# Attention block in the Fourier domain: image norming moved to ScalarE, score products shared with GpSimd, spectra fetched by batch

**Trace summary.** How to read it: one execution, slowest core, us unless ns; L and a number is a source line. 1 busy time by engine, 2 the same in 40 slices (tenths; PEclk the granted TensorE clock), 3 DMA queues, 4 the chain that set the end, 5 groups by cost and what they waited for, 6 DMA issues and landing times. The chain is left out here.

```text
span 1135.7 us, 36579 instructions
## 1 busy us (share of the span) xinstructions
PE 812.6 (72%) x16050; PEld 586.2 (52%) x16050; DVE 734.2 (65%) x1435; ACT 385.4 (34%) x850; POOL 331.6 (29%) x236
## 2 busy tenths in 40 slices
PE   0596057458999994699990599946777766776797
PEld 0464023212222221677770499836677666766686
DVE  5899869847888878555556799954544455553123
ACT  0253033202222225455553366622333333332121
POOL 0022010038999990011110000033443334442000
PEclk9998569859999997899995699968888888888899
DMA  9574160038455540333412376478999999999487
GB/s 359 119 188 97 38 162 1 0 108 327 161 192 171 176 130 0 92 91 95 152 20 81 89 193 180 137 158 193 267 270 272 265 263 264 264 265 222 140 246 218
DMA packets 270382, 189.36 MB, mean 167 GB/s; under 512 B 29060, under 2 KB 259173, under 8 KB 269221
## 3 DMA queue, kind: packets, MB, share of 16 engines
q1 hardware_dynamic: 189763, 131.47, 42.4%
q10 hardware_dynamic: 75426, 44.17, 16.1%
q0 software_dynamic: 5120, 12.75, 4.5%
HBM read 154.45 MB, written 33.07 MB: 165 GB/s over the span
## 5 line engine op out<-in xcount | busy, mean ns | idle before, releaser
L1929 PE MATMUL po<-pa,room 128*32 128x16 f32 x8320 | 146.7, 220 | 85.1 <-DMA room<-_L_conv_weight_imag_dram 58.2
L948 POOL TENSOR_TENSOR q<-wb,xb 128x1536 f32<-128x1536 f32 (+1 forms) x51 | 170.5, 3366 | 101.8 <-DMA wb<-wv 92.6
L1929 PEld LDWEIGHTS po<-pa,room 128*32 128x32 f32 x8320 | 144.2, 162 | 92.9 <-issue 81.6
L1018 DVE TENSOR_TENSOR q<-pw,xb 128x1536 f32<-128x1536 f32 (+1 forms) x85 | 140.7, 1703 | 26.0 <-PE acc L988 15.3
L988 PE MATMUL acc<-q,pt 128*32 128x384 f32 (+1 forms) x1088 | 105.0, 499 | 17.5 <-DVE q L1018 17.4
L2070 DVE TENSOR_TENSOR osl<-po,neg 128x128 f32<-128x128 f32 x64 | 18.4, 287 | 150.7 <-ACT neg L2003 150.7
L1882 POOL DMA_DIRECT2D os_<-osl x64 | 45.3, 713 | 183.8 <-DVE osl L2081 175.5
L1872 POOL COPY cols<-y 128x512 f32<-128x512 f32 x32 | 38.1, 1191 | 151.4 <-POOLq L1636 145.8
L1916 PE MATMUL px<-wbat,cols 128*32 128x130 f32 x2176 | 76.9, 295 | 4.1 <-DVE wbat L2041 3.0
L2003 ACT ACTIVATE neg<-po 128x272 f32<-128x272 f32 x32 | 12.7, 397 | 197.4 <-issue 182.3
L988 PEld LDWEIGHTS acc<-q,pt 128*32 128x32 f32 x1088 | 27.9, 110 | 93.1 <-issue 57.3
(11 more groups left out here) (326 smaller groups left out, 1528.5 us busy)
## 6 DMA issues: line engine op xcount, KB each, us to landing
room<-_L_conv_weight_real_dram ACTq DMA_DIRECT2D x32, 520.0 KB, 9.7
room<-_L_conv_weight_imag_dram ACTq DMA_DIRECT2D x32, 520.0 KB, 12.6
room<-_L_conv_weight_real_dram SPq DMA_DIRECT2D x32, 520.0 KB, 7.0
room<-_L_conv_weight_imag_dram SPq DMA_DIRECT2D x32, 520.0 KB, 10.4
xb<-xns SPq DMA_DIRECT2D x64, 192.0 KB, 3.1
wb<-wv SPq DMA_DIRECT2D x16, 576.0 KB, 5.9
yall<-in_x_dram SPq DMA_DIRECT2D x4, 2048.0 KB, 14.7
xd<-in_x_dram SPq DMA_DIRECT2D x16, 512.0 KB, 4.7
```

The lines of the kernel that those rows point to most:

```text
L948: nc.gpsimd.tensor_tensor(q2[:, t % 2, :, :, 0:m], bc(weights(blk, n), 2, NB), spectra(blk), ALU.mult).then_inc(s_qp, 1)
L1018: V.tensor_tensor(q1[:, t % 2, :, :, 0:m], bc(pw[t % 4][:, 0:3 * m].rearrange("p (r m) -> p r m", r=3), 2, NB), spectra(blk), ALU.mult).th ...
L1929: e = nc.tensor.matmul(po[u][32 * g:32 * g + 32, 512 * q + 16 * m:512 * q + 16 * m + 16], wsl[u][:, :, q * KWF + KWF - 1 - kw], xsl[u][:, ...
```

**Timings so far.**

| what | value |
|---|---|
| timed runs, median | 1137.1 us |
| profiled execution, time / span | 1137.38 us / 1135.7 us |
| TensorE, VectorE, ScalarE, GpSimd busy | 812.6, 734.2, 385.4, 331.6 us |
| mean granted TensorE clock | 0.88 |
| 90 to 110 us: TensorE, VectorE busy, clock | 14.17, 19.83 us, 0.91 |
| 110 to 130 us: TensorE, VectorE busy, clock | 0.00, 19.83 us, 0.50 |
| 160 to 190 us: TensorE, VectorE busy, clock | 25.64, 28.84 us, 0.98 |
| 190 to 220 us: TensorE, VectorE busy, clock | 18.78, 27.30 us, 0.98 |

**Reference program.**

```python
xa = _gn(x).reshape(B * T, 1, H, W)           # group: 4 columns, over all rows and images of a batch
xn = _inorm(xa, norm1_w, norm1_b)             # alpha * xa + beta per image
k = _fno_layer(xn, Kcw, Ksw, 64, 64)          # spectral products with 32 x 17 modes, plus skip
q = _fno_layer(xn, Qcw, Qsw, 64, 64)
v = _fno_layer(xn, Vcw, Vsw, 128, 128)
scores = einsum('bntk,bnsk->bnts', q, k) / sqrt(64 * 64)   # 32 heads, 32 x 32 per batch
p_attn = softmax(scores)
av = einsum('bnts,bnsk->bntk', p_attn, v)
p = _fno_layer(av, Pcw, Psw, 128, 128)
a = _inorm(p + xa, attn_w, attn_b)
...
```

**Modification.**

- Stage one: VectorE's eight passes over `xa` go; ScalarE norms one group of four columns (128 x 512) at a time, two after the copies of each group of images.
- The spectra are fetched into `room` by batch, in stage one, as soon as the batch is stored (batches 0 and 3 after the value weights, whose work space batch 0 lands in).
- The value weights are stored to `wv` in stage two, after the scaled spectra.
- Score products: VectorE makes heads 0 to 10 of each 16 and reads the chunk from PSUM; GpSimd makes heads 11 to 15 from the copy in SBUF. The transposed chunks get a third PSUM buffer.

```diff
@@ stage one, sync queue @@
+                def spectra_back(b):
+                    for q in s_xs:
+                        sp.wait_ge(q, 16 * (GPB // 2) * (b + 1))
+                    sp.dma_start(room[32 * b:32 * b + 32, 0:2 * M2], xs[32 * b:32 * b + 32].rearrange("i m k -> i (m k)")).then_inc(s_xt, 16)
+                for b in range(1, NB - 1):
+                    spectra_back(b)
                 sp.wait_ge(s_wt, 1)
-                full, rest = (NBLK - 1) * MB, KH
-                for n, k in enumerate(POOL_K):
...
-                sp.wait_ge(s_wv, 16 * (2 + 4 * NPL))
+                spectra_back(0)
+                spectra_back(NB - 1)
+                sp.wait_ge(s_wv, 16)
@@ stage one, scalar @@
+                xg = xa.rearrange("p (h g q) -> p g h q", g=NG, q=4)
+
+                def normalise(n):
+                    act.activation(xg[:, n], xg[:, n], ACT.Identity, scale=gs[:, 2, n:n + 1], bias=gs[:, 3, n:n + 1]).then_inc(s_xa, 1)
+
+                act.wait_ge(s_rw, 1)
...
                         act.activation(yb[:, u % 2, 0, :, 0:1], yb[:, u % 2, 0, :, 0:1],
                                        ACT.Identity, bias=rt[:, 1, b:b + 1]).then_inc(s_e1, 1)
+                        for j in range(2):
+                            normalise(2 * g + j)
                         if u:
                             copy_w(b, u - 1)
...
                 copy_w(NB - 1, GPB - 1)
+                act.wait_ge(s_xa, NG)
@@ stage one, vector @@
-                xg = xa.rearrange("p (h w) -> p h w", w=WW)
-                for i in range(4):
-                    q = xg[:, 32 * i:32 * i + 32, :]
-                    ch.link(V.tensor_tensor(q, q, bc(rw[:, 0, :], 1, 32), ALU.mult))
-                    ch.link(V.tensor_tensor(q, q, bc(rw[:, 1, :], 1, 32), ALU.add))
@@ stage two @@
-            tp = [pb(f"tp{i}", [128, 512]) for i in range(2)]
+            tp = [pb(f"tp{i}", [128, 512]) for i in range(3)]
...
-            pny = pb("pny", [128, 512])
+            pny = tp[2][:, NI:2 * NI]
...
+            NDV = 11
+
+            def columns_of(k, v):
+                return tp[k % 2 if v == 0 else 2][:, 0:NI]
@@ stage two, sync queue @@
-                sp.dma_start(xt.rearrange("p w r h -> p (w r h)"), xs.rearrange("i m k -> i (m k)")).then_inc(s_xt, 16)
...
...
+                sp.dma_start(wvn[NHD:2 * NHD].rearrange("n r w h -> n (r w h)"), wvn[0:NHD].rearrange("n r w h -> n (r w h)")).then_inc(s_wvs, 16)
+                for n, k in enumerate(POOL_K):
...
                 sp.wait_ge(s_xns, 16 * 9)
+                sp.wait_ge(s_wvs, 16 * (1 + 4 * NPL))
@@ stage two, gpsimd @@
+                for j in range(NZ):
+                    k, half = j // 2, j % 2
+                    pool.wait_ge(s_rc, 2 * k + 1)
+                    wait(pool, s_zu, j - 1)
+                    w = gt[:, k, 16 * half + NDV:16 * half + 16]
+                    xx = xrm[:, 0, k, :].rearrange("p (b s) -> p b s", b=NB)
+                    nc.gpsimd.tensor_tensor(z[:, j % 2, :, NDV:16], bc(bc(w, 1, NB), 3, NT), bc(xx, 2, 16 - NDV), ALU.mult).then_inc(s_zg, 1)
@@ stage two, tensor @@
                 def region(k):
                     for v in range(2):
                         wait(pe, s_rc, 2 * k + v - 1)
-                        nc.tensor.transpose(tp[v][:, 0:NI], ...
+                        if v == 0:
+                            wait(pe, s_z, 2 * k - 2)
+                        nc.tensor.transpose(columns_of(k, v), ...
...
                     pe.wait_ge(s_z, j + 1)
+                    pe.wait_ge(s_zg, j + 1)
@@ stage two, vector @@
-                    w = gt[:, k, 16 * half:16 * half + 16]
-                    xx = xrm[:, 0, k, :].rearrange("p (b s) -> p b s", b=NB)
-                    V.tensor_tensor(z[:, j % 2], bc(bc(w, 1, NB), 3, NT), bc(xx, 2, 16), ALU.mult).then_inc(s_z, 1)
+                    w = gt[:, k, 16 * half:16 * half + NDV]
+                    xx = columns_of(k, 0).rearrange("p (b s) -> p b s", b=NB)
+                    V.tensor_tensor(z[:, j % 2, :, 0:NDV], bc(bc(w, 1, NB), 3, NT), bc(xx, 2, NDV), ALU.mult).then_inc(s_z, 1)
```

More of the change, by code:

```diff
@@ L275, in build @@
         s_x4, s_m0 = sem("p4_spectra_loaded"), sem("m0_weights_loaded")
+        s_xt = sem("spectrum_loaded")
         crossing = (s_x4, s_m0)
@@ L346, in build @@
             s_wt = sem("value_weights_ready")
+            s_xa = sem("image_columns_normed")
             s_mst, s_mtp, s_mtr = sem("conv_weights_loaded"), sem("conv_weights_transposed"), sem("conv_weights_copied")
-            s_wv = sem("value_weights_stored")
+            s_wv = sem("conv_weight_planes_stored")
             root = Root(sem("p1_root_asked"), sem("p1_root_given"))
@@ L367, in _ @@
                 sp.dma_start(mpl.rearrange("m (z k h) -> k (m z) h", z=2, k=KW), mtr.rearrange("w m r h -> w (m r) h")).then_inc(s_wv, 16)
-                sp.wait_ge(s_wt, 1)
-                full, rest = (NBLK - 1) * MB, KH
-                sp.dma_start(wvn[NHD:2 * NHD].rearrange("n r w h -> n (r w h)"), wvn[0:NHD].rearrange("n r w h -> n (r w h)")).then_inc(s_wv, 16)
-                for n, k in enumerate(POOL_K):
[L372 to L376, removed]
-                sp.wait_ge(s_wv, 16 * (2 + 4 * NPL))
+                def spectra_back(b):
[4 more added lines that the diff above has]
+                    spectra_back(b)
+                sp.wait_ge(s_wt, 1)
+                spectra_back(0)
+                spectra_back(NB - 1)
+                sp.wait_ge(s_wv, 16)
             @block.gpsimd
@@ L644, in build @@
             psc = pb("psc", [128, 1024])
-            pny = pb("pny", [128, 512])
-            s_xt = sem("spectrum_loaded")
+            pny = tp[2][:, NI:2 * NI]
+            s_wvs = sem("value_weights_stored")
             s_wg = sem("gram_weights_loaded")
@@ L663, in build @@
             s_rc = sem("region_chunk_copied")
-            s_z = sem("score_products_ready")
+            s_z, s_zg = sem("score_products_ready"), sem("gpsimd_score_products_ready")
             s_zu = sem("score_products_used")
@@ L700, in _ @@
                 sp.dma_start(tail[:, 0], xsum[:, KW - 1, :]).then_inc(s_xns, 16)
+                full, rest = (NBLK - 1) * MB, KH
+                sp.dma_start(wvn[NHD:2 * NHD].rearrange("n r w h -> n (r w h)"), wvn[0:NHD].rearrange("n r w h -> n (r w h)")).then_inc(s_wvs, 16)
+                for n, k in enumerate(POOL_K):
+                    heads = wvn[PB * k:PB * k + PB].rearrange("n r w h -> n r (w h)")
+                    for r in range(3):
+                        sp.dma_start(wv[:, 0:3 * NPL * full].rearrange("j (q n r m) -> j q n r m", q=NBLK - 1, n=NPL, r=3)[:, :, n, r],
+                                     heads[:, r, 0:full].rearrange("j (q m) -> j q m", m=MB)).then_inc(s_wvs, 16)
+                    sp.dma_start(wv[:, 3 * NPL * full:].rearrange("j (n r m) -> j n r m", n=NPL, r=3)[:, n], heads[:, :, full:]).then_inc(s_wvs, 16)
                 sp.wait_ge(s_xns, 16 * 9)
+                sp.wait_ge(s_wvs, 16 * (1 + 4 * NPL))
             @block.gpsimd
@@ L707, in _ @@
                 nc.gpsimd.tensor_tensor(xsum[:, :, :], xt[:, :, 0, :], xt[:, :, 1, :], ALU.add).then_inc(s_sum, 1)
+                for j in range(NZ):
[5 more added lines that the diff above has]
+                    nc.gpsimd.tensor_tensor(z[:, j % 2, :, NDV:16], bc(bc(w, 1, NB), 3, NT), bc(xx, 2, 16 - NDV), ALU.mult).then_inc(s_zg, 1)
             @block.scalar
             def _(act):
-                act.wait_ge(s_xt, 16)
+                act.wait_ge(s_xt, 16 * NB)
                 act.activation(xt[:, RW:KW], xt[:, RW:KW], ACT.Copy, scale=v1("alpha")).then_inc(s_xh, 1)
@@ L721, in region @@
                         act.wait_ge(s_r, i + 1)
-                        act.activation(xrm[:, v, k, :], tp[v][:, 0:NI], ACT.Copy).then_inc(s_rc, 1)
+                        act.activation(xrm[:, v, k, :], columns_of(k, v), ACT.Copy).then_inc(s_rc, 1)
                 def gram_copies(kw):
@@ L731, in gram_copies @@
                         act.wait_ge(s_ny, 1)
-                        act.activation(xg[:, kw % 2, 1, :], pny[:, 0:NI], ACT.Copy).then_inc(s_tw, 1)
+                        act.activation(xg[:, kw % 2, 1, :], pny, ACT.Copy).then_inc(s_tw, 1)
                 region(0)
@@ L748, in region @@
                         wait(pe, s_rc, 2 * k + v - 1)
-                        nc.tensor.transpose(tp[v][:, 0:NI], xr[:, v, 4 * k:4 * k + 4].rearrange("p c h -> p (c h)"), ident[:, :]).then_inc(s_r, 1)
+                        if v == 0:
+                            wait(pe, s_z, 2 * k - 2)
+                        nc.tensor.transpose(columns_of(k, v), xr[:, v, 4 * k:4 * k + 4].rearrange("p c h -> p (c h)"), ident[:, :]).then_inc(s_r, 1)
                 def gram_transpose(kw):
@@ L759, in gram_step @@
                     if kw == KW - 1:
-                        nc.tensor.matmul(pny[:, 0:NI], ny[:, :], xg[:, kw % 2, 0, :], start=True, stop=True).then_inc(s_ny, 1)
```

(3 more changed lines are left out.)

**After the run.** Change in run time: -3.7%.

The changed kernel takes 1094.61 us (median of 4 runs, 1091.58 to 1098.02) against 1136.82 us: a ratio of 0.9631, 95% interval 0.9600 to 0.9662, or 42 us less. The profiled execution took 1093.65 us, with a span of 1092.0 us against 1135.7 us.

A forecast was written before the change was run, and what follows sets the result against it. The prediction took VectorE as the limit of both changed stages, with TensorE close behind in the score loop. Its sum: 1137.1 - 34 (stage one) - 9.5 (score loop) = 1093.6, say 1093.5 us, range 1086 to 1101.

The forecast's parts named there:

- the two main terms: Stage one with image normalisation, 34 us less by an earlier scaling start; score stage, 9.5 us less.
- The forecast's start at 112 us: End of stage one: scaling of the spectra starts at 112 instead of 146.7 us, set by the last spectrum store.
- the moved stores: Value weights' stores, 15 us of issuing, follow the spectrum stores, end long before stage two does and cost nothing.
- 1 us of slip: Stage one: allowance of 1 us, with ScalarE's group of eight images at 3.2 to 3.4 of its 3.50 us.
- the last quarter of the fetch: End of stage one, after the last store lands and one barrier: 3 to 5 us against 8.4 for the whole.
- the score loop: Score stage: 26 products at 1.75 us, 45.5 us, plus 4 us, making 49.5 against 59 us; a gain of 9.5.
- its start at half clock: Score loop: TensorE at half clock through the first few products, where a product took it 3.4 us; adds 4 us.
- VectorE's 11 heads: Score products: eleven sixteenths, 1408 elements, take 1.56 us on VectorE.
- GpSimd's 5: Score products: five sixteenths, 640 elements, take 1.4 us on GpSimd.
- The feared rival: Score loop: GpSimd's share takes 4.0 us sharing memory access with VectorE, 104 against 59 us, total about 1148; slower 0.02.
- ScalarE's norming of 512 elements: Stage one: two normings per group of eight images at some 0.6 us each, bringing the group to 3.2 to 3.4 us.

**Why the prediction was right, and where two steps missed.**

The forecast was 1093.5 us; the kernel took 1094.61. The direction, the mechanism and the sum held, but that the number came within 1.1 us is luck: the two main terms were each off by 3.5 to 4 us, in opposite directions, and cancelled. (The forecast's start at 112 us is 34.7 us below 146.7; its sum took 34.)

**The main cause, shown.** Stage one had been ended by VectorE, which normed the images in eight passes (35.7 us) behind its weight work, up to 137 us, while the last spectrum's store was issued at 104.59. Nothing in the next stage needs the normed images. With ScalarE norming them in the shadow of TensorE's transforms, the scaling of the spectra starts at 116.58 instead of 146.66 us, 30.1 of the 43.7 us between the two profiled spans. With everything else of the change kept and only the norming put back on VectorE, it started at 137.95 us and the kernel took 1118.09 us.

**It took the other parts, too.** The norming's move alone, on the kernel before, gave a start of 130.79 us: the stores of the value weights held the queue until 119 us, and the whole fetch stood behind them. With only these stores put back into stage one the changed kernel started scaling at 127.87 us and took 1107.09 us. Three waits lay one behind another, VectorE, the store queue, and the fetch behind the barrier; the gains of removing them one at a time (15.9 us for the first alone) say little about removing all. The prediction had the norming and the stores right. It had the moved stores cost nothing, and that no later work waits for them is seen in the stretch from the last product to stage three, 30.78 us before and 30.31 after.

**First miss: the start of the scaling, forecast at 112 us, measured 116.58.** The step took the last store as issued where it was before, at 104.59, with 1 us of slip, then 2.5 us for it to land and 3 to 5 us for the last quarter of the fetch. The store was issued at 108.14, which is 2.5 of the 4.6 us missed. It took 3.3 us to land, and the last quarter, issued at 111.5 us, then took 5.1 us, the upper end. The store was late since the copy before it waited 2.11 us for the buffer of an earlier store, which was issued at 101.68 and landed 5.1 us later, beside the fetch of batch 0. It takes two things for that. With no fetch in stage one the same store landed in 2.9 us, and the last stores were issued back to back from 104.50 us, with ScalarE norming as in the changed kernel. With the fetches kept but VectorE norming again, the earlier store had been issued at 99.77, ahead of the fetch of batch 0 (100.81), landed in 3.1 us, and the last store was issued at 105.03. So the fetch lengthens a store beside it, and the norming on ScalarE puts a store that matters there. The fetch by batch is worth 3.1 us only (scaling from 119.66 without it), though it takes three quarters of an 8.5 us transfer off the path. Fetching batch 0 last freed the stores, but put two quarters on the path, and started the scaling at 116.97 us: no better.

**Second miss: the score loop, forecast at 49.5 us, measured 46.1.** The step took TensorE for the limit of the changed loop, at 1.75 us a product, and 4 us more for its start at half clock. The limit was right: in the steady part of 18 products TensorE was busy for all of the 29.50 us, and nothing waited for VectorE's products, where before the change TensorE had waited for them 12 times, 8.1 us in all. Both sizes were too large. The steady period was 1.64 us, though the first rounds, with two gram columns each, took 1.85 to 2.07; over the loop this is 1.0 us less than forecast. The half clock cost about 1.6 us and not 4 (below), the other 2.4. VectorE's 11 heads took 1618 ns on average (forecast 1.56 us), 1.54 us from start to start where VectorE did not wait, and GpSimd's 5 took 1269 ns (forecast 1.4), so the split itself was priced well. With all products back on VectorE the loop took 57.8 us and the kernel 1109.09 us: the split is worth 11.7 us of the loop's 13.0.

**The clock.** The granted clock was 0.50 (1.2 GHz) from the pause at the end of stage one until 128 us, 6 us after TensorE's first work of stage two, and 0.96 to 1.00 (2.4 GHz) from there; before the change it was 0.50 until some 161 us, 9 us after its first work. In the changed kernel one round of TensorE fell into the low clock: 3.4 us from one product's scores to the next (124.83 to 128.24), against 1.85 us for a round of the same work at full clock (130.32 to 132.17). So the low clock cost about 1.6 us. Before the change two rounds fell into it, the second in part. Why the clock came back sooner is open. The pause before it, 17 us instead of 48, does not explain it: with the last two fetches exchanged the pause was much the same (17.7 us), yet the fourth product began 7.4 us after the first instead of 6.5, as it did with the norming back on VectorE and a pause of 39 us.

**The feared rival.** By it, GpSimd and VectorE would have shared memory access and GpSimd's share would have taken 4.0 us. It took 1.27 us, and VectorE's part at 1618 ns for 1408 elements is 1.15 ns an element, against 1.12 when it made all 2048 alone. The Trainium skill, page "SBUF — State Buffer", section "Who interferes with whom", says that a VectorE instruction with at most one SBUF input, outside its two-port modes, does not contend with GpSimd, and that one with two SBUF inputs does contend with GpSimd's reads. The trace agrees with the first half: the change lets VectorE read the chunk from PSUM while GpSimd reads the copy in SBUF. The second half is seen in one short overlap: before the change the first product, with both operands in SBUF, ran beside the last 0.54 us of a sum on GpSimd and took 2.68 us where the second took 2.28; read from PSUM beside the same sum it took 2.29. This suggests that reading the chunk from PSUM is what kept the rival off; the split with both engines on the SBUF copy was not tried.

**What to carry to other kernels.**

When an engine ends a stage with work that the next stage does not read, move it into the shadow of an engine that waits there; then look at once for what stood just behind it, here a queue of small stores and a fetch behind a barrier, since taking the first away alone gave half (15.9 of 30.1 us). A fetch started early is not free when the stores that feed its last part run beside it: price it by when the last store leaves, and not only by the bytes taken off the path. When a product is shared with a slower engine, look at what takes the results: here VectorE can start a product every 1.54 us and GpSimd needs 1.27, both under TensorE's 1.64 a round, so a finer split would gain little. Two engines that are both busy nearly throughout are told apart by which of them is waited for.

**What the runs showed of the hardware.**

- A fetch into 32 partitions is slower than one into 128. One transfer of 2.16 MB into all 128 partitions reached 418 GB/s before the change and 439 with the fetch put back into stage two (8.5 and 8.8 us from issue to use); one of 0.54 MB into 32 partitions, in the changed kernel, reached 245 GB/s with the DMA engines busy throughout (share 1.00 from 112 to 114 us), and two of them in flight together 262 (each figure the highest over 2 us). The Trainium skill, page "SBUF — State Buffer", section "Door 1: The DMA port swizzle", has it that partitions 0 to 31 reach 8 of the 16 DMA ports, for at most about 218 GB/s against 436. By its table partitions 96 to 127, into which the fetch of 245 GB/s went, lie on the other eight. The trace agrees in kind; the rate seen here for 32 partitions is higher than that figure, and the measurement decides.
- Small stores suffer beside other transfers. The fourteenth store of 132 KB landed 2.9 us after its issue with nothing beside it and 5.1 us beside a 0.54 MB fetch; the copy that needed its buffer waited 0.17 us (for TensorE alone) and 2.11 us. Beside the value weights' small-piece stores the same copy waited 6.65 us.
- A product on VectorE with both operands in SBUF was slowed by GpSimd's sum beside it, 2.68 us against 2.28; with one operand in PSUM it was not, 2.29 against 2.28.
- ScalarE's norming of 512 elements in runs of four (16 bytes, 512 bytes apart) took 0.80 us each and 1.51 us for two in a row, against the 0.6 us each that the forecast took; TensorE's period of 3.50 us just held it.
